# Normalising half of the chunks on ScalarE, copying half of the transposes on VectorE, and moving the table angles behind the slots, in both FFN calls

### What does this kernel compute?

```python
def _layernorm(x, axis=-1, eps=1e-05):
    m = jnp.mean(x, axis=axis, keepdims=True)
    v = jnp.var(x, axis=axis, keepdims=True)
    return (x - m) / jnp.sqrt(v + eps)

def _L0_ffn_ref(hidden_states, gate_w, shared_gate, shared_up, shared_down, r_gate, r_up, r_down):
    x = hidden_states.reshape(-1, h)                       # 2048 tokens x 128
    shared_out = _swiglu(x, shared_gate, shared_up, shared_down)
    logits = x @ gate_w.T                                  # 8 experts
    top_id = jnp.argmax(logits, axis=-1)
    score = jax.nn.sigmoid(jnp.max(logits, axis=-1))
    xs = x * score[:, None]
    ...
    # routed_out: each token's row of xs through the SwiGLU of its own expert
    return (shared_out + routed_out).reshape(b, s, h)

x = x + _L0_attn_a_ref(_layernorm(x), ...)     # four layers of retention
x = x + _L0_ffn_ref(_layernorm(x), ...)        # first FFN call
x = x + _L0_attn_b_ref(_layernorm(x), ...)     # oscillator; uses cos(t * freqs) and decay ** t
x = x + _L0_ffn_ref(_layernorm(x), ...)        # second FFN call, same weights
```

### Which lines change?

Who normalises, who copies, and where the angles stand.

In both FFN calls VectorE normalises the even chunks and ScalarE the odd ones, with a bias of minus mean times scale that VectorE works out first. ScalarE has its eight normalisations ahead of its copies in program order. ScalarE copies blocks 0 and 2 of the transposes, VectorE blocks 1 and 3. In the first call the table angles move from behind the normalisation to behind the slots and the scaled rows, ahead of the first product of the shared expert. In the oscillator one semaphore takes over the work of two. New waits keep the scaled rows behind ScalarE's chunks.

```diff
--- before.py
+++ after.py
@@ -832,8 +832,8 @@
 
 
 def ffn_semaphores(nc, ctx):
-    names = ("ones_set", "aggr_done", "rs_chain", "rs_ready", "xn_ready", "xnT_psum",
-             "xnT_ready", "logits_ready", "route_chain", "hot_ready", "ranks_ready", "slot_ready",
+    names = ("ones_set", "aggr_done", "rs_chain", "rs_ready", "xn_ready", "xn_by_act", "xnT_psum",
+             "xnT_ready", "xnT_by_dve", "logits_ready", "route_chain", "hot_ready", "ranks_ready", "slot_ready",
              "expert_ready", "top_ready", "score_tanh", "xs_ready", "gate_psum", "up_psum", "gate_silu", "hs_ready",
              "shared_ready", "shared_added", "scattered", "xt_psum", "xtT_ready",
              "gu_ready", "silr_ready", "hr_ready", "y_psum", "yt_ready",
@@ -870,6 +870,7 @@
 
         mv = sb("mv", [P, NCH, 2])
         var, vy, vt, rs = (sb(n, [P, NCH]) for n in ("var", "vy", "vt", "rs"))
+        nmr = sb("nmr", [P, NCH])
         xn = sb("xn", [P, NCH, D])
         xnT = sb("xnT", [P, NCH, P])
         top_logit = sb("top_logit", [P, NCH])
@@ -962,7 +963,11 @@
 
             @blk.scalar
             def _(act):
-                for b in range(NCH // 4):
+                act.wait_ge(s["rs_ready"], 2)
+                for c in range(1, NCH, 2):
+                    act.activation(xn[:, c], x[:, c], ACT.Identity, scale=rs[:, c:c + 1], bias=nmr[:, c:c + 1]) \
+                       .then_inc(s["xn_by_act"], 1)
+                for b in range(0, NCH // 4, 2):
                     act.wait_ge(s["xnT_psum"], b + 1)
                     act.activation(xnT[:, 4 * b:4 * b + 4].rearrange("p a b -> p (a b)"), banks[:, b, :],
                                    ACT.Copy).then_inc(s["xnT_ready"], 1)
@@ -1017,12 +1022,12 @@
 
                 def transposes(b):
                     for c in range(4 * b, 4 * b + 4):
-                        pe.wait_ge(s["xn_ready"], c + 1)
+                        pe.wait_ge(s["xn_by_act" if c % 2 else "xn_ready"], c // 2 + 1)
                         ins = pe.transpose(banks[:, b, (c % 4) * P:(c % 4) * P + P], xn[:, c], eye)
                     ins.then_inc(s["xnT_psum"], 1)
 
                 def logits(b):
-                    pe.wait_ge(s["xnT_ready"], b + 1)
+                    pe.wait_ge(s["xnT_by_dve" if b % 2 else "xnT_ready"], b // 2 + 1)
                     for c in range(4 * b, 4 * b + 4):
                         ins = pe.matmul(banks[:, 4, c * EXPERTS:(c + 1) * EXPERTS], xnT[:, c], w["gate"][:],
                                         start=True, stop=True)
@@ -1117,7 +1122,9 @@
                 dve.wait_ge(s["rs_chain"], 1)
                 rsqrt(dve, var[:], vy[:], vt[:], s["rs_chain"], 1, s["rs_ready"], rs[:])
                 dve.wait_ge(s["rs_ready"], 1)
-                for c in range(NCH):
+                dve.scalar_tensor_tensor(out=nmr[:], in0=mv[:, :, 0], scalar=-1.0, in1=rs[:], op0=ALU.mult,
+                                         op1=ALU.mult).then_inc(s["rs_ready"], 1)
+                for c in range(0, NCH, 2):
                     dve.tensor_scalar(xn[:, c], x[:, c], mv[:, c, 0:1], rs[:, c:c + 1],
                                       ALU.subtract, ALU.mult).then_inc(s["xn_ready"], 1)
 
@@ -1129,8 +1136,10 @@
                     ins.then_inc(s["route_chain"], 1)
                     dve.wait_ge(s["route_chain"], n[0])
 
-                if tables:
-                    tables.angle(dve)
+                for b in range(1, NCH // 4, 2):
+                    dve.wait_ge(s["xnT_psum"], b + 1)
+                    dve.tensor_copy(xnT[:, 4 * b:4 * b + 4].rearrange("p a b -> p (a b)"), banks[:, b, :]) \
+                       .then_inc(s["xnT_by_dve"], 1)
                 rev = route["rev"]
                 logits = banks[:, 4, 0:NCH * EXPERTS].rearrange("p (c e) -> p c e", e=EXPERTS)
                 dve.wait_ge(s["logits_ready"], NCH // 4)
@@ -1166,6 +1175,7 @@
                 dve.tensor_copy(xs[:, :, D:ROW].bitcast(I32), token_ids[:, 0:NCH].unsqueeze(2))
                 dve.wait_ge(s["score_tanh"], 1)
                 link(dve.tensor_scalar(score[:], score[:], 0.5, 0.5, ALU.mult, ALU.add))
+                dve.wait_ge(s["xn_by_act"], 2)
                 scaled(0)
 
                 dve.wait_ge(s["ranks_ready"], 1)
@@ -1187,8 +1197,11 @@
                 link(dve.tensor_tensor(place[:], place[:], hot[:], ALU.mult))
                 link(dve.tensor_reduce(slot_f[:], place[:].rearrange("p e c -> p c e"), AX.X, ALU.add))
                 dve.tensor_copy(slot[:], slot_f[:]).then_inc(s["slot_ready"], 1)
+                dve.wait_ge(s["xn_by_act"], NCH // 2)
                 for b in range(1, NCH // BLK):
                     scaled(b)
+                if tables:
+                    tables.angle(dve)
                 shared_hidden(0)
 
                 link(dve.tensor_tensor(past[:], spread(route["tile_no"].unsqueeze(2), 2, EXPERTS),
@@ -1284,8 +1297,7 @@
             "taps_ready", "conv_ready", "qr_ready", "xc_ready", "qk_ready", "sq_ready", "raw_ready",
             "ss_ready", "q_chain", "q_rs", "scales_ready", "kn_ready", "qn_ready", "cos_ready", "bias_added",
             "keys_psum", "qt_psum", "v_ready", "g_ready", "th_ready", "m_ready",
-            "keyed", "mem_chain", "read_ready", "centred_ready", "scaled_ready", "o_chain", "o_rs", "out_ready",
-            "halved")}
+            "keyed", "mem_chain", "read_ready", "centred_ready", "scaled_ready", "o_chain", "o_rs", "out_ready")}
         RL = RS_LINKS
 
         with nc.Block() as blk:
@@ -1293,7 +1305,7 @@
             def _(pool):
                 pool.memset(xT[:, 0:3], 0.0).then_inc(s["edges"], 1)
                 pool.memset(one[:], 1.0).then_inc(s["edges"], 1)
-                pool.tensor_scalar(w["g_b"][:], w["g_b"][:], 0.5, None, ALU.mult).then_inc(s["halved"], 1)
+                pool.tensor_scalar(w["g_b"][:], w["g_b"][:], 0.5, None, ALU.mult).then_inc(s["edges"], 1)
 
                 for k in range(4):
                     pool.tensor_scalar(taps[:, k], eye, w["conv_w"][:, k:k + 1], None, ALU.mult) \
@@ -1303,8 +1315,7 @@
 
             @blk.scalar
             def _(act):
-                act.wait_ge(s["edges"], 2)
-                act.wait_ge(s["halved"], 1)
+                act.wait_ge(s["edges"], 3)
                 def transposed(b):
                     act.wait_ge(s["xt_psum"], b + 1)
                     act.activation(xT[:, 3 + W * b:3 + W * b + W], banks[:, XT_BANKS[b], :], ACT.Copy) \
```

### Where does the old version spend its time?

How to read it: one execution, slowest core, us unless ns; L and a number is a source line. 1 busy time by engine, 2 the same in 40 slices (tenths; PEclk the granted TensorE clock), 3 DMA queues, 4 the chain that set the end, 5 groups by cost and what they waited for, 6 DMA issues and landing times. The chain is left out here.

```text
span 633.3 us, 13620 instructions
## 1 busy us (share of the span) xinstructions
PE 549.3 (87%) x4368; PEld 422.1 (67%) x4368; DVE 490.8 (77%) x1769; ACT 345.4 (55%) x783; POOL 218.0 (34%) x224
## 2 busy tenths in 40 slices
PE   0679999999999999999975799997199998798991
PEld 0456788778877878877753558796056776555990
DVE  5979988888888888888887862787758999663652
ACT  0347878777877877877744281477134320112760
POOL 3144424433443442443310763166100000053562
PEclk9979999999999999999989788899599999789997
DMA  8917400000000000000000312032200000012225
GB/s 292 378 64 126 70 2 2 1 3 2 3 1 2 3 1 2 2 2 2 2 1 1 110 40 64 4 94 64 66 1 1 2 1 1 1 38 64 66 75 153
DMA packets 32197, 28.53 MB, mean 45 GB/s; under 512 B 4384, under 2 KB 29344, under 8 KB 31872
## 3 DMA queue, kind: packets, MB, share of 16 engines
q1 hardware_dynamic: 27232, 20.69, 11.9%
q0 software_dynamic: 2496, 5.13, 2.4%
q10 hardware_dynamic: 2400, 1.84, 0.9%
HBM read 18.44 MB, written 9.21 MB: 44 GB/s over the span
## 5 line engine op out<-in xcount | busy, mean ns | idle before, releaser
L442 POOL TENSOR_TENSOR att<-att,small 128x512 f32<-128x512 f32 x64 | 82.0, 1282 | 175.3 <-ACT att L345 175.3
L959 POOL DMA_INDIRECT rows_back<-ffn_yt,ffn_xt x46 | 46.4, 1009 | 52.6 <-DVE ffn_yt L1232 51.4
L345 ACT ACTIVATE att<-banks 128x512 f32<-128x512 f32 x64 | 38.8, 606 | 44.6 <-PE banks L485 44.6
L353 ACT ACTIVATE xz<-resid,nmr,rs 128x128 f32<-128x128 f32 x128 | 56.6, 501 | 5.0 <-DVE nmr L785 5.0
L672 DVE TENSOR_TENSOR att<-banks,small 128x512 f32<-128x512 f32 x64 | 44.0, 687 | 11.3 <-PE banks L485 11.1
L485 PE MATMUL banks<-qexp,qkT 32*128 32x256 f32 x512 | 46.6, 434 | 6.4 <-DVE att L672 6.4
L1095 PE MATMUL banks<-ffn_xtT,ffn_wt 128*128 128x128 f32 x368 | 49.7, 278 | 1.9 <-DVE ffn_hr L1226 0.7
L460 POOL TENSOR_TENSOR qk<-cosq,sinq 128x512 f32<-128x512 f32 x32 | 40.8, 1276 | 21.2 <-DVE cosq L721 21.1
L1095 PEld LDWEIGHTS banks<-ffn_xtT,ffn_wt 128*128 128x128 f32 x368 | 44.7, 191 | 3.3 <-ACT ffn_wt L990 1.6
L831 PE MATMUL banks<-small 128*128 128x512 f32 x38 | 24.6, 802 | 24.1 <-POOL osc_taps L1299 17.0
L952 POOL DMA_INDIRECT rows_in<-ffn_xs,ffn_slot x32 | 31.4, 983 | 30.4 <-DVE ffn_slot L1189 21.2
(11 more groups left out here) (242 smaller groups left out, 1449.7 us busy)
## 6 DMA issues: line engine op xcount, KB each, us to landing
rot<-in_rot SPq DMA_DIRECT2D x3, 1024.0 KB, 12.0
routed_sb<-in_routed SPq DMA_DIRECT2D x1, 3072.0 KB, 11.6
rows_in<-zero_rows SPq DMA_DIRECT2D x2, 1483.5 KB, 14.7
ffn_xt<-rows_in SPq DMA_DIRECT2D x46, 64.5 KB, 1.9
ffn_yg<-rows_back SPq DMA_DIRECT2D x8, 256.0 KB, 3.9
rot<-in_rot ACTq DMA_DIRECT2D x1, 1024.0 KB, 13.5
w<-in_W SPq DMA_DIRECT2D x2, 512.0 KB, 7.5
times<-in_times SPq DMA_DIRECT2D x1, 1024.0 KB, 4.5
```

The source lines that it names most:

```text
L345: act.activation(att[:, c, HALF:HEADS].rearrange("p (r e) n -> p r e n", e=PER_TILE), b_att[:, 2:4, c], ACT.Copy).then_inc(s["att_raw"], 1)
L353: ins = act.activation(xz[:, n], resid[:, (g % GROUPS) * 2 + n % 2], ACT.Identity, scale=rs[:, n:n + 1], bias=nmr[:, n:n + 1])
L442: pool.tensor_tensor(att[:, c, HALF:HEADS], att[:, c, HALF:HEADS], spread(causal.unsqueeze(1), 1, HALF), ALU.mult) \
L959: pool.indirect_dma_start(rows_back, bass.IndirectOffsetOnAxis(ap=token, axis=0), yt[:, j % RING], None).then_inc(stored[j % RING], 16)
```

### How fast was the old version?

| what | before |
|---|---|
| time, median of 3 runs | 634.07 us (631.28 to 635.52) |
| the profiled execution: its own time, its span | 635.11 us, 633.3 us |
| busy: PE, PEld, DVE, ACT, POOL | 549.3, 422.1, 490.8, 345.4, 218.0 us |
| first call: chain up to the logits, 349.2 to 360.3 us | DVE 9.41, PE 10.30, ACT 2.39 us busy; granted PE clock 0.88 |
| first call: routing, 360.3 to 367.2 us | DVE 6.34, PE 4.91, ACT 1.73 us busy; clock 0.50 |
| first call: shared expert and decays by token, 367.2 to 397.0 us | DVE 11.77, PE 28.93, ACT 15.48 us busy; clock 0.90 |
| second call: end of the chain and the routing, 544.0 to 555.0 us | DVE 6.45, PE 9.07, ACT 2.50 us busy; clock 0.81 |

### What happened to the run time?

Slower: a run takes 1.3% more time than it did.

Over ten runs each, the changed kernel took 644.88 us (641.93 to 646.92) and the kernel before 638.00 us (631.28 to 641.87). The ratio is 1.0129, with a 95% interval of 1.0093 to 1.0166: slower, by about 8 us. The first three of the ten runs of before, known ahead of the prediction, had a median of 634.07 us and lay low in its scatter. The profiled execution of the changed kernel took 645.28 us, with a span of 643.5 us.

What follows compares the result with a forecast made beforehand. Both FFN calls were taken as bound by one chain: scale, normalise, transpose, copy, logits. 634.1 + 3.9 (first call) + 1.1 (second) = 639.1 us, 640.6 with the slow clock; it took 639.9 us, range 636.5 to 643.5.

Steps and rivals of the forecast that it cites:

- The base: Whole kernel before the change: 634.1 us, to which the predicted losses of both FFN calls were added.
- The first copy is held up: Both FFN calls: ScalarE's eight normalisations delay its copy of block 0, by 2.3 us in the first, 1.1 us in the second.
- TensorE makes nothing up behind it: First call: transposes of blocks 2 and 3 stand behind the first logits in TensorE's program, so the full 2.3 us stays.
- The angles cost 2.0 us: First call, ahead of the first shared product: 2.60 us of angles meet 0.59 us of idle time, adding 2.0 us.
- Routing gives back 0.4 us: First call: routing operations that shared time with GpSimd's doublings may run faster, giving back 0.4 us.
- The slow clock: First call's logits: if the clock falls at the same moment, more of the chain lies behind it, perhaps 1.5 us more.
- The way to the other side: Both calls: if VectorE alone held the chain, halving normalisation gains 2 us each, 630 us; chance of over 1% faster 0.04.

Runs made afterwards that it cites:

- the angles in VectorE's gap: The changed kernel with the table angles run in VectorE's idle time between its two copies of transposes: 1.0093 of the kernel before, 646.37 us.
- doubling ScalarE's hold: The changed kernel with each of ScalarE's eight normalisations run twice ahead of the first copy, output the same: 658.92 us, 1.0275 of the kernel before.
- the early copy: The changed kernel with ScalarE normalising four chunks, copying block 0, normalising the other four, then copying block 2: 1.0028 of the kernel before.
- both orders altered: The changed kernel with ScalarE copying block 0 behind four normalisations and the angles between VectorE's copies: 1.0029 of the kernel before, 643.34 us.

### Why was the prediction right in direction and too low in size?

The main cause of the loss is the order of ScalarE's program. Its eight normalisations stand ahead of its copy of block 0, and the first logits need that copy. With the work split as in the change, but four of the normalisations put behind that copy, the ratio to the kernel before fell from 1.0129 (1.0102 on another chip) to 1.0028. The second cause is the table angles: moved alone, they made the kernel before 1.0038 times as long (1.0011 to 1.0065).

The prediction had both causes and the direction right. It forecast 639.9 us, 5.8 us above its base, in a range of 636.5 to 643.5 us; 644.88 us were measured. Two of its terms were too low: the base, which by itself put the time above the range, and the allowance for TensorE's slow clock. It gave 0.53 to a time within 1% of before and 0.43 to one slower by more; the kernel was 1.3% slower.

- **The base: the step that failed.** The prediction added its 5.8 us to 634.07 us, the median of three runs. Ten runs had 638.00 us, 3.9 us more. On 638.00 us the same sum gives 643.8 us, and 644.88 us lies inside a range moved up with it; on 634.07 us the measured change (6.9 us between the medians, 8.2 us by the ratio) gives 641.0 to 642.3 us, inside the range as it stood. A sign of it was in the profile of the kernel before, whose execution of 635.11 us had a mean granted clock of 0.944. In 29 runs of this kernel on another chip, the five at 0.943 or more took 636.5 to 638.6 us, and the nine at 0.928 or less took 641.6 to 644.1 us. The clocks of the three runs themselves are not known, so that this cause of their low times is not shown.
- **The first copy is held up: right, and each term somewhat too large.** The prediction took 0.44 us for a normalisation, from two that took 0.88 us together. Eight took 3.19 us and not 3.6, since one starts 0.39 us behind the other and only the last one's full 0.48 us counts. The first copy came 1.8 us later in the first call (2.3 were forecast) and 0.5 us later in the second (1.1).
- **TensorE makes nothing up behind it: right.** The transposes of blocks 2 and 3 stand behind the first logits in its program. The logits began 1.6 and 0.5 us later, with TensorE idle for 1.69 us ahead of them in the first call.
- **The angles cost 2.0 us: right.** From slots to the first shared product it was 2.56 us before and 4.53 us after, and 1.93 us with the angles in VectorE's gap. They had been free, since VectorE was waiting for the logits; behind the slots TensorE waits for VectorE.
- **Routing gives back 0.4 us: right.** From the row that reads the logits to the slots it took 6.45 us before and 6.08 us after. Before, these operations met GpSimd's doublings, and a multiplication of 128x128 took 0.47 us; now it takes 0.29 us. The angles had pushed the doublings there: beside them the pair of doublings of 128x32 took 2.89 us, and 0.70 us once they had moved. The Trainium skill states in "SBUF — State Buffer", section "SBUF: two separate sides", that VectorE and GpSimd share one pair of ports as an exclusive lock. The traces agree, the other way round too: a scatter issued while the angles ran took GpSimd 2.47 us instead of 0.97 us, without harm in this call, since GpSimd was done with the last scatter at 393.3 us of the span and the tiles' matmuls began at 409.7 us.
- **The slow clock: right as a risk, too small as a term.** The prediction allowed up to 1.5 us for it, in the logits of the first call alone, and left it half out of the likeliest time. In the first trace the slow logits cost 1.6 us there and 2.0 us in the second call; in a second trace of the same kernel they cost next to nothing in either (they took 5.1 and 4.7 us, against 5.7 and 4.6 before). What the traces show as fixed (first logits +1.6 and +0.5 us, angles +2.0, routing -0.4) comes to 3.7 us, where the prediction had 5.0 us; the runs lost 6.9 us by the medians, and 6.5 us by the ratio on another chip. So some 3 us lie behind the waits, where the forecast time held 0.8 us. That a wait brings such a cost with it was shown by doubling ScalarE's hold: 6.2 us more of fixed waits cost 11 us, give or take 3, with the logits of both calls at half the clock (8.5 us instead of 4.7) and the mean granted clock at 0.9233 instead of 0.9333. In both calls TensorE had stood idle for 3.2 us ahead of these logits.
- **The way to the other side, a gain from halving VectorE's 4.20 us: it did not come.** VectorE was done with its chunks in 2.18 us, but the first copy had never waited for the last chunk. It needs four.

What stays open: how much of these 3 us is clock. On one chip the changed kernel's mean granted clock was that of the kernel before (0.9333 and 0.9342), so that the loss is not a lower clock overall; only where the slow stretches lie can differ, and two profiles of a thing that varies from run to run don't give its mean. The decays by token with their warm-up show it: they took 16.1 and 16.3 us in the changed kernel against 14.7 before, but 13.0 us with the early copy, 13.0 us in the kernel before with only the angles moved and 13.1 us with the hold doubled. The 1.4 us that this stretch adds in the first trace are therefore not shown to be the change's. With both orders altered the kernel stood at 1.0029 (0.9999 to 1.0060), so that up to 0.6% may have another source.

### What carries over to other kernels?

Before moving work to an engine that looks idle, read what that engine does next and who waits for it: here 3.2 us on a ScalarE with 55% load stood right ahead of the one copy that the next stage needed. Interleave such work in the order in which its results and the copies are needed, four chunks, copy, four chunks, and the same split costs almost nothing. An operation that runs inside a wait is free; before it is moved, look at the idle time in front of the instruction that it will then stand ahead of (0.59 us here, for an operation of 2.60 us), and where the matmuls behind a wait are as small as these (8 columns each), reckon the wait at more than its length (11 us for 6.2 us here, give or take 3). Take the base of a forecast from more than three runs, or read their clocks: the kernel before alone took 636.5 to 644.1 us in 29 runs.

### What did the runs show of the hardware?

A stretch in which TensorE is busy all the time can still run at half the clock. The decays by token, 64 matmul records of 8 columns followed by a warm-up with 512 columns, took 16.10 us of which TensorE was busy 16.10 us, at a granted clock of 0.59, and 13.00 us at 0.74 in another kernel with the same instructions. In the first of these traces the clock was at 1.00 for the first 2.9 us and at 0.50 for the 13.2 us behind, with TensorE busy all of both. The warm-up behind the decays ran 5.47 us; the same six records took 2.81 us at full clock at the start of the call. So the same instructions take up to 3 us more or less from one execution to another, more than the change moved in any one place.
